# Output sums at the tail of a gated cross-attention and mixture-of-experts kernel: one group on GpSimd, the others one add at a time between VectorE's splits

## What was changed

GpSimd, which has nothing to do after its last scatter, makes both adds of the third group in the order of arrival (group 1). VectorE's function for the two adds is cut in two, one for each add. Group 3 keeps its place. Of group 0 one add stands after the first split of step 7 and one after the second; both adds of group 2 stand after the fourth split. The order of the stores is as before.

```diff
         GROUPS_OUT = (3, 0, 1, 2)
+        BY_POOL = 2
...
             for n, g in enumerate(GROUPS_OUT[1:]):
-                sp.wait_ge(summed, n + 2)
+                if n + 1 == BY_POOL:
+                    sp.wait_ge(pooled, 1)
+                else:
+                    sp.wait_ge(summed, n + 2 if n + 1 < BY_POOL else n + 1)
                 sp.dma_start(out_rows[:, group(g), :], xs_all[:, group(g), :]).then_inc(out_stored, 16)
...
+            g = GROUPS_OUT[BY_POOL]
+            pool.wait_ge(got[g], 16 * TOPK)
+            nc.gpsimd.tensor_tensor(y_got[0][:, group(g), :], y_got[0][:, group(g), :], y_got[1][:, group(g), :],
+                                    ALU.add).then_inc(pair_pooled, 1)
+            pool.wait_ge(pair_pooled, 1)
+            nc.gpsimd.tensor_tensor(xs_all[:, group(g), :], xs_all[:, group(g), :], y_got[0][:, group(g), :],
+                                    ALU.add).then_inc(pooled, 1)
...
-            def add_got(n):
-
-                g = GROUPS_OUT[n]
+            def add_pair(n):
+
+                g = GROUPS_OUT[n if n < BY_POOL else n + 1]
                 dve.wait_ge(got[g], 16 * TOPK)
                 nc.vector.tensor_tensor(y_got[0][:, group(g), :], y_got[0][:, group(g), :], y_got[1][:, group(g), :],
                                         ALU.add).then_inc(pair_summed, 1)
+
+            def add_got(n):
+
+                g = GROUPS_OUT[n if n < BY_POOL else n + 1]
                 dve.wait_ge(pair_summed, n + 1)
                 nc.vector.tensor_tensor(xs_all[:, group(g), :], xs_all[:, group(g), :], y_got[0][:, group(g), :],
                                         ALU.add).then_inc(summed, 1)
...
+            add_pair(0)
             add_got(0)
             dve.wait_ge(summed, 1)
             add_last(EARLY)
-            hidden_rests(LAST, late, rests=[lambda: add_got(1), lambda: add_got(2), lambda: add_got(3)])
+            hidden_rests(LAST, late, rests=[lambda: add_pair(1), lambda: add_got(1)])
+            add_pair(2)
+            add_got(2)
             add_last(LAST)
```

More of the change, by code:

```diff
@@ L265, in build @@
         table_loaded, pair_summed, summed = sem("table_loaded"), sem("pair_summed"), sem("summed")
+        pair_pooled, pooled = sem("pair_pooled"), sem("pooled")
         got = [sem(f"got{i}") for i in range(NT // GROUP_OUT)]
```

## The program it belongs to

```python
# x: (2, 1024, 256): 2048 tokens of 256 values; 16 heads; 8 experts, top 2; 2 shared experts; hidden width 512
x = x + tanh(g_xattn[0]) * cross_attention(_layernorm(x), ctx)
xf = _layernorm(x).reshape(-1, 256)
sh = gelu(einsum('nd,sdh->snh', xf, sw1) + sb1[:, None, :])
shared_out = (einsum('snh,shd->nd', sh, sw2) + sb2.sum(0)) / 2
gates = xf @ router_w + router_b
topv, topi = top_k(gates, 2)
comb = einsum('nke,nk->ne', one_hot(topi, 8), softmax(topv))
h = gelu(einsum('nd,edh->enh', xf, w1) + b1[:, None, :])
y = einsum('enh,ehd->end', h, w2) + b2[:, None, :]
x = x + tanh(g_ffn[0]) * (shared_out + einsum('ne,end->nd', comb, y))
```

## Where the time went without the edit

| | |
|---|---|
| time, median of 3 runs | 435.25 us (435.0 to 437.21) |
| the profiled execution | 436.04 us, span 434.3 us |
| PE busy | 398.8 us, 92% |
| DVE busy | 274.1 us, 63% |
| ACT busy | 250.9 us, 58% |
| POOL busy | 235.1 us, 54% |
| mean granted TensorE clock | 0.959 |
| 428.50 to 434.30 us | PE busy 0.74 us, DVE 2.90 us, POOL 0.00 us |

### Its profile

How to read it: one execution, slowest core, us unless ns; L and a number is a source line. 1 busy time by engine, 2 the same in 40 slices (tenths; PEclk the granted TensorE clock), 3 DMA queues, 4 the chain that set the end, 5 groups by cost and what they waited for, 6 DMA issues and landing times.

```text
span 434.3 us, 8879 instructions
## 1 busy us (share of the span) xinstructions
PE 398.8 (92%) x2756; PEld 367.6 (85%) x2757; DVE 274.1 (63%) x572; ACT 250.9 (58%) x600; POOL 235.1 (54%) x272
## 2 busy tenths in 40 slices
PE   7989999999999999999546997999999999999995
PEld 6968799999998888999425996899999999999994
DVE  1677888888989855976402876545554455555377
ACT  2647546475655457767220862766767777667741
POOL 6247475888877636387772007455555555553200
PEclk9999999999999998999755998999999999999999
DMA  8950000000000660066002001222222222231295
GB/s 247 313 187 0 3 25 13 26 14 12 24 12 26 203 222 14 0 206 185 3 2 6 0 2 48 61 74 75 74 72 82 75 72 72 75 82 49 74 354 190
DMA packets 31495, 35.56 MB, mean 82 GB/s; under 512 B 8930, under 2 KB 25516, under 8 KB 31468
## 3 DMA queue, kind: packets, MB, share of 16 engines
q1 hardware_dynamic: 26620, 24.91, 18.6%
q0 software_dynamic: 4768, 10.28, 7.9%
q10 hardware_dynamic: 80, 0.02, 0.0%
HBM read 25.79 MB, written 9.42 MB: 81 GB/s over the span
## 4 chain that ended last, share of the span: by engine, by line
PE 71%; DVE 10%; issue 8%; ACT 7%; POOL 3%; DMA 1%; DVEq 0%; POOLq 0%; ACTq 0%
PE psum L1138 13%; PE psum L1151 12%; PE psum L995 8%; PE psum L1062 7%; PE psum L973 7%; PE psum L1031 6%; PE psum L1169 4%; PE psum L949 2%; PE psum L1127 2%; PE psum L877 2%; PE psum L914 2%; POOL half_sum L524 1%; PE psum L860 1%; ACT Eb L699 1%; ACT early_stage L766 1%
## 5 line engine op out<-in xcount | busy, mean ns | idle before, releaser
L596 POOL DMA_INDIRECT y_tok<-ysl,table x39 | 38.4, 985 | 50.4 <-ACT ysl L821 50.4
L589 POOL DMA_INDIRECT xsl<-y_rows,table x39 | 38.5, 988 | 44.8 <-DVE early_hT_lo L1370 28.2
L1549 DVE COPY hs<-psum 128x512 f32<-128x512 f32 x39 | 27.0, 691 | 50.5 <-PE psum L1151 27.0
L838 ACT ACTIVATE hr<-psum,b_cur 128x128 f32<-128x128 f32 x156 | 44.5, 372 | 3.6 <-PE psum L1169 2.0
L766 ACT ACTIVATE early_stage<-psum,vec_col 128x256 f32<-128x256 f32 x48 | 19.9, 466 | 40.3 <-PE psum L1031 22.9
L821 ACT ACTIVATE ysl<-psum,table 128x256 f32<-128x256 f32 x39 | 18.5, 475 | 38.0 <-PE psum L1138 33.1
L580 POOL DMA_INDIRECT names<-named,pos x32 | 34.3, 1071 | 9.6 <-issue 9.6
L540 POOL TENSOR_TENSOR Eb<-Eb,rinv 128x512 f32<-128x512 f32 x32 | 33.6, 1071 | 7.1 <-DVE rinv L1311 7.1
L524 POOL TENSOR_TENSOR half_sum<-Eb 128x512 f32<-128x512 f32 x16 | 20.6, 1290 | 24.8 <-ACT Eb L699 24.8
L1062 PE MATMUL psum<-sw_lo,early_hT_hi 128*128 128x256 f32 x96 | 27.4, 312 | 5.1 <-issue 4.8
L727 ACT ACTIVATE yTb<-psum 128x256 f32<-128x256 f32 x16 | 6.2, 385 | 43.1 <-PE psum L1014 43.1
(11 more groups left out here) (223 smaller groups left out, 1214.2 us busy)
## 6 DMA issues: line engine op xcount, KB each, us to landing
w_raw<-in_L_ffn_w SPq DMA_DIRECT2D x2, 4096.0 KB, 14.0
y_got<-y_tok SPq DMA_DIRECT2D x8, 512.0 KB, 7.4
xs_all<-in_x SPq DMA_DIRECT2D x4, 512.0 KB, 12.8
sw_raw<-in_L_ffn_sw SPq DMA_DIRECT2D x2, 1024.0 KB, 13.3
y_rows<-ybuf SPq DMA_DIRECT2D x16, 128.0 KB, 1.7
out<-xs_all SPq DMA_DIRECT2D x3, 512.0 KB, 3.0
wq_sb<-in_L_xattn_Wq SPq DMA_DIRECT2D x2, 512.0 KB, 7.1
wo_sb<-in_L_xattn_Wo SPq DMA_DIRECT2D x1, 1024.0 KB, 15.1
```

Of the source, the lines that this page charges most:

```text
L589: nc.gpsimd.indirect_dma_start(xsl[:, s % 2, :], None, y_rows, bass.IndirectOffsetOnAxis(ap=table[:, s, 0:1].bitcast(I32), axis=0)).then_i ...
L596: nc.gpsimd.indirect_dma_start(y_tok, bass.IndirectOffsetOnAxis(ap=table[:, s, 1:2].bitcast(I32), axis=0), ysl[:, s % 2, :], None).then_in ...
L838: last = nc.scalar.activation(hr[:, m, :], bank[4 + par][:, m * P:(m + 1) * P], ACT.Gelu, bias=b1_cur[:, par, m:m + 1])
L1549: nc.vector.tensor_copy(hs[:, :], bank[2 + par][:, :]).then_inc(h_ready, 1)
```

## Timing with the edit

Slower: a run takes 0.88% more time than it did.

The kernel after takes 439.79 us (median of 12 runs) beside 436.35 us for the kernel before (12 runs): a ratio of 1.0088, 95% interval 1.0065 to 1.0111. It is slower by about 3.4 us, where 2.1 us of gain were forecast.

What follows compares the result with a forecast made beforehand. VectorE's late last split was taken to bound the tail, with TensorE the bound after the change. A gain of 2.3 us less 0.2 for the store queue gave 2.1 of 435.25 us: 433.1 us, range 432.4 to 434.5.

Steps and rivals of the forecast that it cites:

- TensorE is idle for 2.18 us behind VectorE's late last split: Tail, last project of step 7: TensorE no longer waits, its last products start near 428.3 instead of 430.61, gaining 2.3 us.
- 0.7 us had been forecast: Tail after the change: TensorE itself is the new bound, leaving VectorE 0.7 us of slack.
- GpSimd takes 4.8 us for two adds: Group 1's two adds on GpSimd at 2.39 us each, from 422 to about 426.8 us.
- off the path: GpSimd's two adds in the tail, done by about 426.8 us, were claimed not to lengthen the kernel.
- GpSimd and VectorE may slow each other on the same memory: Tail rival: VectorE's 4 us beside GpSimd's adds doubles, last adds late, about 437 us; slower by over 0.5%: chance 0.09.
- the queue of stores: End of kernel: stores of groups 1 and 2 lie closer to the last two, 1.5 us each; 0.1 to 0.3 us lost.

## Looking back

### Why the prediction was wrong

The kernel after took 439.79 us beside 436.35 us before, where 433.1 us had been forecast. The main cause: GpSimd's closing drain ends 9.1 us after GpSimd's last instruction, and the launch doesn't end before it. With one group's sums (group 1) on GpSimd its last add ends at 429.72 us, the drain at 438.8 and the span at 439.0, though the last stores were in at 437.0. The kernel's end is then a sum on GpSimd alone: the group's data in at 423.99, adds of 2.40 and 3.26 us with 0.07 between them, 9.1 us of drain, 0.2 us to close. The number that shows it: one memset of 0.1 us on GpSimd, added to the kernel before at the time of VectorE's last sum, costs by itself 5.15 us of the tail, which is the time from ScalarE's first activation of step 6 to the end of the span (443.04 us beside 437.73 us). And with GpSimd's adds replaced by memsets that hold up nobody on VectorE, the kernel still takes 441.12 us beside 437.73 us. A second cause comes on top and would have been enough to lose the gain, as with it the last stores are in 1.55 us later than before: a two-input add on GpSimd and VectorE's two-input instructions wait for each other.

Step by step:

- TensorE is idle for 2.18 us behind VectorE's late last split, and the new order removes that: right. With GpSimd's adds left out the tail is 2.19 us shorter than before (435.84 us beside 437.73 us), and VectorE has 0.68 us to spare ahead of the final adds; 0.7 us had been forecast.
- GpSimd takes 4.8 us for two adds, from 422 to about 426.8: right in start and unhindered length. The data came 15.6 us into the tail, which is 422.4 us by the times of before, and the first add took 2.40 us. The second took 3.26 us because it had to wait for VectorE. The Trainium skill, GPSIMD Engine Reference, Engine selection, puts GpSimd at about half of VectorE's speed for two-input elementwise work; this trace agrees, with 2.40 us beside 1.23 us.
- So these adds are "off the path": this is the step that failed. It followed GpSimd's work to the store that needs it and no further. Nothing was read of what GpSimd does behind its last instruction, though the closing row was in the trace of before: 9.1 us from the last scatter's end at 408.18 to the drain's end at 417.3. By an estimate from these numbers, adds that end at 426.8 put the drain's end at 435.9 and the kernel's at 436.1, 1.8 us later than the 434.3 us of before, even if nothing else goes wrong.
- GpSimd and VectorE may slow each other on the same memory, and then it is about 437 us: named as the way to the other side, and not in the sum; a loss of over 0.5% was given a chance of 0.09. It happened, though not as a general slowing. An add of VectorE went from 1.23 to 2.71 us and two splits from 1.3 to 3.48 us. With two spare adds on GpSimd placed early, so that the drain stays hidden, the exclusion alone costs 2.28 us of the tail in the order of before (439.84 us beside 437.73 us). The engines take turns whole instruction by whole instruction: each of VectorE's stretched adds ends 1.08 us after the add of GpSimd that held it up, close to its own 1.23 us, and of the two splits only the first is stretched. The Trainium skill, SBUF — State Buffer, SBUF: two separate sides, states this rule: VectorE with two SBUF inputs and a GpSimd instruction that reads SBUF share a port pair, which one of them holds "for the whole instruction; the other fully blocks". The trace agrees in each part that it shows: adds against adds are stretched, VectorE's instructions with a PSUM operand are not (0.42 us for a subtraction that lay wholly beside GpSimd's first add), and beside GpSimd's memsets VectorE's add keeps its 1.23 us.
- The sum gave back 0.1 to 0.3 us for the queue of stores: right with GpSimd's adds left out (final adds 2.45 us earlier, last stores in 2.19 us earlier), too small where group 1's store is late. In the kernel after, the final adds begin 0.60 us later than before and the last stores are in 1.55 us later. With the memsets the final adds begin as early as with GpSimd idle, but the last stores are in 1.6 us later (26.5 us into the tail instead of 24.9), and there group 1's store is issued only when the memsets end at 430.3 us, with the others close behind it. That the queue is the cause of these last differences is read from the times of issue; no run moved the stores alone.

The 3.15 us of the tail add up from the tail times. The new order alone brings the last stores in 2.19 us earlier. GpSimd's adds move them 3.7 us later: 3.05 us in the start of VectorE's final adds, the rest behind it. The drain then holds the end 1.6 us longer than the close of the kernel before did. -2.2 + 3.7 + 1.6 is 3.1. The parts don't add when they are taken away one by one: without the exclusion the drain still sets the end, and without the drain the stores would still be in 1.55 us later than before.

### What to carry to other kernels

An engine that has long been idle at the tail of a kernel is not free: before giving it the last work, read in the trace how long its closing drain takes behind its last instruction, and place that work so that the drain is over before the last store. For GpSimd here that means nothing later than 9.1 us ahead of the end. When work moves from VectorE to GpSimd, list what VectorE executes meanwhile: here its two-input instructions with all data in SBUF that came up beside a GpSimd add waited until that add had ended, while VectorE's instructions that read PSUM, and all of them beside GpSimd's memsets, kept their lengths.

### What the runs showed of the hardware

- GpSimd's closing drain ended 9.1 us after its last instruction in all six profiles, whether that was a scatter to DRAM (before, and with GpSimd's adds left out), an add (after, and the early adds) or a memset (one word, or 128x1024). I had not expected it, and why it takes 9.1 us stays open. All six kernels also scatter rows to DRAM from GpSimd, so whether the drain is as long without that was not run. VectorE's drain, in the kernel that writes one word late, was over at 434.0 us, just when its last add was, and SP's took 0.007 us in the kernel after.
- In the kernel after, the profile's list of waits puts SP's last stretch of 1.8 us down to TensorE's queue, but TensorE's drain was over at 431.7 us (0.8 us from 430.9). Only GpSimd's drain ends at the right time (438.8). A closing wait is better read from the engines' DRAIN rows than from the engine named.
- The exclusion is by whole instructions and runs in both directions: in the kernel after GpSimd's second add grew by 0.86 us, and its drain still ended 9.1 us after that add, so the kernel's end moved by as much. With the two spare adds placed early the second grew by 0.46 us (2.39 to 2.85 us).
